# Separate PSUM banks in the front, a spaced transition to the experts, and step 0 with tanh gates

## The edit

Images 1, 2 and 3 are embedded into banks 1, 6 and 7 (before: 1, 0 and 1), the turned tokens and the keys and queries of the two dense images get different banks, and waits on those banks go. ScalarE normalises image 2 after the dense copies, and GpSimd spreads the queries of image 0 before it keeps the own tokens of image 2. The third residual of group 0 moves from tile 26 to 24, and its third norm and turn move from the experts into the front. The last group of values is copied out at the end of the front, and its inversion and normalisation run on VectorE at the start of the experts; group 1's output projection follows unit 2. In step 0, and for the two routing weights, a sigmoid is made as 0.5 + 0.5 tanh(x/2): ScalarE makes the tanh, GpSimd adds and halves it for the input and output gates, VectorE for the routing weights. The diff is cut to its core.

```diff
-    act.activation(c["w2"][:, 0, :], c["gap"][:], ACT.Sigmoid)
-    act.activation(c["w2"][:, 1, :], c["gap"][:], ACT.Sigmoid, scale=-1.0).then_inc(S["w2_ready"], 1)
+    act.activation(c["half"][:], c["gap"][:], ACT.Tanh, scale=0.5).then_inc(S["w2_ready"], 1)
...
-def third_residual(dve, keep, c, S, gr):
+def scale_residual(dve, keep, c, S, gr):
     n = 3 * gr + 1
-    dve.wait_ge(S["rstd_ready"], n + 1)
+    dve.wait_ge(S["moments_ready"], n + 1)
     for i in range(BG):
         ins = dve.scalar_tensor_tensor(c["yn"][:, i, :], c["r2"][:, i, :], c["mom"][0:NQ, n % 2, i, 0:1], keep["rows"][0:NQ, R_LN2G],
                                        ALU.subtract, ALU.mult)
     ins.then_inc(S["y_scaled"], 1)
+
+
+def third_residual(dve, keep, c, S, gr):
+    n = 3 * gr + 1
+    dve.wait_ge(S["rstd_ready"], n + 1)
     dve.wait_ge(S["y_scaled"], gr + 1)
     for i in range(BG):
...
+    dve.tensor_scalar(c["w2"][:, 0, :], c["half"][:], 0.5, 0.5, ALU.mult, ALU.add)
+    dve.tensor_scalar(c["w2"][:, 1, :], c["half"][:], -0.5, 0.5, ALU.mult, ALU.add).then_inc(S["shares_ready"], 1)
+    dve.wait_ge(S["shares_ready"], gr + 1)
...
-        turn_banks, kq_banks, v_banks = (ps[:, n * BANK:(n + 2) * BANK] for n in (2, 4, 6))
-        TURN, AV = 4 * BANK, 6 * BANK
...
+        def turn_banks(b):
+            return ps[:, 2 * BANK:4 * BANK] if b == 0 else ps[:, 0:2 * BANK]
+
+        def kq_banks(b):
+            return ps[:, 4 * BANK:6 * BANK] if b == 0 else ps[:, 2 * BANK:4 * BANK]
+
         def tokens_psum(b, t):
-            first = (0, 2 * BANK, 3 * BANK)[t] if b == 0 else (b % 2) * BANK + t * HID
+            first = (0, 2 * BANK, 3 * BANK)[t] if b == 0 else (None, 1, 6, 7)[b] * BANK + t * HID
             return ps[:, first:first + HID]
...
             keep_dense(0)
-            apply(2)
             copy_tokens(1)
             copy_values(0)
             keep_dense(1)
             copy_values(1)
+            apply(2)
             apply(3)
...
+                if n == N + 1:
+                    act.wait_ge(S["eps_ready"], 1)
+                    act.activation(s["unused"][:], s["zero"][0:1, 0:1], ACT.Gelu)
+            copy_out(act, keep, C, ps, LAST)
+            keep_turned(act, keep, C, closing_bank, 0)
...
+            spread_queries(0)
             keep_own(2)
-            spread_queries(0)
             keep_own(3)
             spread_queries(1)
...
+            pool.tensor_scalar(keep["b_half"][:], keep["b"][:], 0.5, None, ALU.mult).then_inc(C["b_half_ready"], 1)
...
+                    scale_residual(dve, keep, c, C, 0)
+                if n == 24:
                     third_residual(dve, keep, c, C, 0)
-            dve.wait_ge(loads["closing"], 16 * 8)
-            normalise(dve, B * GROUPS - 1)
+            third_norm(dve, keep, c, C, 0)
         @block.tensor
...
-                    if b >= 2:
-                        pe.wait_ge(S["tokens_read"], b - 1)
...
-                else:
-                    pe.wait_ge(S["xT_ready"], b)
-                turn_normed(b, turn_banks, 0, PLACES).then_inc(S["n1_turned"], 1)
+                turn_normed(b, turn_banks(b), 0, PLACES).then_inc(S["n1_turned"], 1)
...
+            def values_dense(b):
                 if b >= 1:
                     pe.wait_ge(S["v_ready"], b)
+                else:
+                    pe.wait_ge(S["tokens_read"], B)
                 project_values(b, v_banks, 0, NT).then_inc(S["v_psum"], 1)
...
             turn_dense(1)
+            values_dense(0)
             project_dense(1)
+            values_dense(1)
...
+            turn_tokens(pe, keep, C, closing_bank, 0, c["n2"], 2, C["n2_turned"])
+            sums(pe, keep, C, ps, LAST)
...
-        SPREAD0 = 5
-        WEIGH_LAG = (6, 2, 2, 1)
-        OUTPUT_LAG = (9, 8, 6, 4)
+        SPREAD0 = 6
+        WEIGH_LAG = (8, 2, 2, 1)
+        OUTPUT_LAG = (10, 8, 6, 4)
...
+                    e = UNITS[u][1]
+                    if UNITS[u][0] == 0 and g != GG:
+                        act.activation(gate(u, g), gate_psum(u, g), ACT.Tanh, bias=keep["b_half"][:, e, g:g + 1], scale=0.5
+                                       ).then_inc(S["gate_read"], 1)
+                    else:
+                        act.activation(gate(u, g), gate_psum(u, g), ACT.Tanh if g == GG else ACT.Sigmoid, bias=keep["b"][:, e, g:g + 1]
+                                       ).then_inc(S["gate_read"], 1)
...
-            keep_turned(act, keep, C, bank5, 0)
-            choice_weights(act, c, C, 0)
+            act.wait_ge(C["b_half_ready"], 1)
             for u in range(U):
-                if u == 1:
+                if u == 6:
                     scale_tokens(act, keep, c, C, bank7, 1)
                 gate_values(u, 0)
                 if u >= 1:
                     tanh_c(u - 1)
-                if u == 10:
+                if u == 12:
                     keep_turned(act, keep, C, bank7, 1)
                 gate_values(u, 1)
                 if u == 2:
-                    keep_routes(act, keep, C, bank6, 0)
+                    choice_weights(act, c, C, 0)
+                if u == 7:
+                    keep_routes(act, keep, C, bank5, 0)
+                    read_spread0(0)
                     gelu(act, keep, c, C, bank7, 1, 0)
                     gelu(act, keep, c, C, bank4, 1, 1)
-                if u == 10:
+                    read_spread0(1)
+                if u == 12:
                     choice_weights(act, c, C, 1)
-                if u == 12:
+                if u == 13:
                     keep_routes(act, keep, C, bank7, 1)
-                if 0 <= u - SPREAD0 < E:
+                if 2 <= u - SPREAD0 < E:
                     read_spread0(u - SPREAD0)
-                for e in due(u, 2, 3):
+                for e in due(u, 2, 2):
...
                 if st == 0:
+                    pool.tensor_scalar(gate(u, IG), gate(u, IG), 1.0, 0.5, ALU.add, ALU.mult).then_inc(S["i_ready"], 1)
+                    pool.wait_ge(S["i_ready"], u + 1)
                     pool.tensor_tensor(result(u)[1], gate(u, IG), gate(u, GG), ALU.mult).then_inc(S["c0_ready"], 1)
+                    pool.wait_ge(S["gate_read"], gates_before(u) + 3)
+                    pool.tensor_scalar(gate(u, OG), gate(u, OG), 1.0, 0.5, ALU.add, ALU.mult).then_inc(S["o_ready"], 1)
...
-                if u == 0:
-                    norm_rstd(pool, c, C, 3, NQ)
                 if u < U:
                     inputs(u)
-                if u == 1:
+                if u == 3:
+                    norm_rstd(pool, c, C, 3, NQ)
+                if u == 7:
                     mlp_residual(pool, keep, c, C, 1)
-                if u == 6:
+                if u == 9:
                     norm_rstd(pool, c, C, 4, NQ)
...
+                if UNITS[u][0] == 0:
+                    dve.wait_ge(S["o_ready"], u + 1)
...
-            third_norm(dve, keep, c, C, 0)
-            first_residual(dve, keep, c, C, bank7, 1)
-            choose_experts(dve, keep, c, C, bank6, 0)
-            first_norm(dve, c, C, 1)
-            lay_out_routes(dve, keep, c, C, 0)
+            invert(dve, keep, C, ps, LAST)
+            normalise(dve, keep, C, LAST)
             for u in range(U + 1):
                 if u >= 1:
                     hidden(u - 1)
+                if u == 1:
+                    choose_experts(dve, keep, c, C, bank5, 0)
+                if u == 2:
+                    lay_out_routes(dve, keep, c, C, 0)
+                if u == 3:
+                    first_residual(dve, keep, c, C, bank7, 1)
+                if u == 4:
+                    weigh_choices(dve, c, C, 0)
                 if u == 5:
+                    first_norm(dve, c, C, 1)
+                if u == 9:
                     second_residual(dve, c, C, bank7, 1)
-                if u == 7:
+                    scale_residual(dve, keep, c, C, 1)
+                if u == 10:
                     third_residual(dve, keep, c, C, 1)
-                if u == 8:
+                if u == 11:
                     third_norm(dve, keep, c, C, 1)
-                if u == 10:
+                if u == 12:
                     choose_experts(dve, keep, c, C, bank7, 1)
-                if u == 11:
+                if u == 13:
                     lay_out_routes(dve, keep, c, C, 1)
+                    weigh_choices(dve, c, C, 1)
                 if u in LATER:
                     forget(u)
                     cell(u)
-                for e in due(u, 1, 2):
+                for e in due(u, 1, 1):
                     choose1(e)
-                for e in due(u, 2, 3):
+                for e in due(u, 2, 2):
                     choose2(e)
                 for e in due(u, 2, -1):
...
-            project(pe, keep, C, bank7, 1)
-            turn_tokens(pe, keep, C, bank5, 0, c["n2"], 2, C["n2_turned"])
-            route(pe, keep, C, bank6, 0)
+            pe.wait_ge(C["n2T_ready"], 1)
             for u in range(U + OUTPUT_LAG[-1]):
                 if u < U:
                     unit(u)
...
```

(89 more changed lines are left out.)

55 lines of the change are left out of this document (25 added, 30 removed).

## The program it belongs to

```python
h = concatenate([tokens(x), txt], axis=1)                       # 4 images x 709 positions x 128
# attention block on n1 = layernorm(h)
logits = einsum('bhqd,bhkd->bhqk', q, k) * scale + bias
out = (softmax(logits) @ v).reshape(B, T, C) @ w_out + b_out
x = layernorm(n1 + out, ln1_g, ln1_b)
x = layernorm(x + gelu(x @ w_mlp1 + b_mlp1) @ w_mlp2 + b_mlp2, ln2_g, ln2_b)
h = h + x
# experts on n2 = layernorm(h); the scan runs over the 4 images
top_vals, top_idx = top_k(n2 @ router_w + router_b, 2)
rw = softmax(top_vals)                                          # two weights: sigmoid(gap), sigmoid(-gap)
def step(carry, xt):                                            # for each of 8 experts
    i_, f_, g_, o_ = split(xt @ Wi + h @ Wh + b, 4)
    c = sigmoid(f_) * c + sigmoid(i_) * tanh(g_)
    h = sigmoid(o_) * tanh(c)
    return (h, c), h @ Wo + bo
h = h + sum over the two chosen experts of rw * y
```

## The kernel as it stood

| what | before |
|---|---|
| time, median of 3 runs | 197.24 us |
| the profiled execution's own time | 195.39 us |
| its span on the slowest core (core 1) | 193.3 us |
| spans of the 8 cores | 191.0 to 193.3 us |
| mean granted TensorE clock of the cores | 0.956 to 0.982 |
| busy of the span: TensorE, its weight loads | 86%, 77% |
| busy of the span: VectorE, ScalarE, GpSimd | 64%, 60%, 40% |

### One profiled run, no edit

The page is one execution under the profiler, slowest core; times in us unless marked ns, Lnnn a source line. Parts: engine busy times, 40 slices in busy tenths (PEclk is TensorE's granted clock), DMA queues, the critical chain, the costliest instruction groups (busy, mean ns, idle before and its releaser), DMA issues. The chain is left out here.

```text
span 193.3 us, 4432 instructions; the slowest of 8 cores (191.0 to 193.3 us)
## 1 busy us (share of the span) xinstructions
PE 166.2 (86%) x1503; PEld 148.8 (77%) x1503; DVE 123.8 (64%) x443; ACT 115.4 (60%) x314; POOL 76.4 (40%) x164
## 2 busy tenths in 40 slices
PE   0993988677799899999895999779799999999993
PEld 0993976565777788978774899669598888999991
DVE  4006775294674778796666823786979799955343
ACT  0200318786685587659840699837488778756561
POOL 0022866762501084124132242673736355334231
PEclk9997599999999999999999559999999999999999
DMA  6999993477630369940000000000000000000000
GB/s 173 249 303 285 224 302 117 123 177 157 155 112 3 81 175 280 288 203 3 0 3 0 0 5 0 2 0 3 0 0 0 5 13 0 3 0 10 3 0 21
DMA packets 7272, 16.81 MB, mean 87 GB/s; under 512 B 1746, under 2 KB 3426, under 8 KB 6994
## 3 DMA queue, kind: packets, MB, share of 16 engines
q1 hardware_dynamic: 6290, 14.11, 26.1%
q10 hardware_dynamic: 960, 2.43, 4.3%
HBM read 13.44 MB, written 0.18 MB: 70 GB/s over the span
## 5 line engine op out<-in xcount | busy, mean ns | idle before, releaser
L1207 ACT ACTIVATE e_gate<-ps,k_b 128x181 f32<-128x181 f32 (+3 forms) x120 | 39.1, 379 | 15.9 <-PE ps L1406 14.4
L1406 PE MATMUL ps<-k_n2T,k_Wi 128*128 128x90 f32 (+1 forms) x240 | 43.9, 281 | 0.0
L1406 PEld LDWEIGHTS ps<-k_n2T,k_Wi 128*128 128x128 f32 x240 | 40.2, 205 | 0.2
L1405 PE MATMUL ps<-e_start,k_Wh 128*128 128x181 f32 (+1 forms) x128 | 33.1, 341 | 2.6 <-DVE e_start L1311 2.6
L900 PE MATMUL ps<-f_w_tok,f_shared 128*128 128x128 f32 (+5 forms) x120 | 19.2, 339 | 8.3 <-DMA f_shared<-in_patches 5.3
L900 PEld LDWEIGHTS ps<-f_w_tok,f_shared 128*128 128x128 f32 (+5 forms) x120 | 18.8, 216 | 8.5 <-DMA f_w_tok<-in_tok_W 5.2
L1266 POOL TENSOR_TENSOR e_ig<-e_gate 128x181 f32<-128x181 f32 (+2 forms) x24 | 11.4, 476 | 32.4 <-ACT e_gate L1207 32.4
L1405 PEld LDWEIGHTS ps<-e_start,k_Wh 128*128 128x128 f32 x128 | 19.3, 191 | 5.1 <-DVE e_start L1311 3.4
L656 ACT ACTIVATE f_logits<-f_logits,f_top 120x709 f32<-120x709 f32 x18 | 16.0, 890 | 11.5 <-DVE f_top L834 11.4
L1005 PE MATMUL ps<-f_kS,f_q_hi 128*120 128x512 f32 (+1 forms) x48 | 17.5, 366 | 1.3 <-DVE f_top L834 0.9
L834 DVE CUSTOM_DVE_ANT_0 f_logits<-ps,f_bias 120x709 f32<-120x709 f32 x18 | 15.9, 893 | 3.6 <-issue 3.6
(11 more groups left out here) (155 smaller groups left out, 357.6 us busy)
## 6 DMA issues: line engine op xcount, KB each, us to landing
k_Wi<-in_Wi SPq DMA_DIRECT2D x1, 2048.0 KB, 10.0
k_Wh<-in_Wh SPq DMA_DIRECT2D x1, 2048.0 KB, 16.9
f_bias<-in_bias SPq DMA_DIRECT2D x6, 332.3 KB, 15.5
f_shared<-in_patches ACTq DMA_DIRECT2D x3, 574.0 KB, 10.0
k_Wh<-in_text SPq DMA_DIRECT2D x4, 384.0 KB, 14.2
f_kS<-f_k_hi SPq DMA_DIRECT2D x8, 177.5 KB, 2.8
f_kS<-f_k_lo SPq DMA_DIRECT2D x8, 177.5 KB, 3.0
k_w_mlp<-in_w_mlp SPq DMA_DIRECT2D x2, 256.0 KB, 4.2
```

The costliest lines, as they stand in the source:

```text
L1207: act.activation(gate(u, g), gate_psum(u, g), ACT.Tanh if g == GG else ACT.Sigmoid, bias=keep["b"][:, UNITS[u][1], g:g + 1]).then_inc(S["g ...
L1405: pe.matmul(out, keep["Wh"][:, e, cols], begin(u, H), start=True, stop=False)
L1406: ins = pe.matmul(out[:, 0:x.shape[1]], keep["Wi"][:, e, cols], x, start=st == 0, stop=True)
```

## Measured

Slower: a run takes 11.8% more time than it did.

The changed kernel takes 222.07 us (median; 219.29 to 226.92), against 197.11 us of the kernel before: a ratio of 1.118, with a 95% interval of 1.113 to 1.123. The profiled execution took 220.42 us, its spans are 209.1 to 218.5 us (before: 191.0 to 193.3), and the mean granted clock of the cores fell from 0.956 to 0.982 to between 0.891 and 0.924.

A forecast was written before the change was run, and what follows sets the result against it. Two latency chains, in the front and at the transition to the gates, were taken to bound the kernel. The sum was 3 + 3.5 - 0.3 - 0.5 = 5.7 us, 197.24 to 191.5 us, between 188.0 and 195.3.

The forecast's parts named there:

- Steps 1 to 3 are paced by TensorE at full clock and keep their length, perhaps 0.5 us longer.: Recurrent steps 1 to 3: length kept, at most about 0.5 us added by the later routes of group 1.
- The strongest way to the other side: Step 0 to step 2: GpSimd delays, low clock and late routes lose 7 us against 6.5 gained, 197.8 us; slower 0.06.
- 3 us arrive at the first scores.: Front: own banks let image 0's turn come 4.3 us earlier, of which 3 us reach the first scores.
- The gates 3.5 us earlier relative to the front.: Transition: first group normed and turned inside the front, so gates start 3.5 us earlier relative to it, at about 101.
- A unit costs GpSimd 1.6 us in step 0: Step 0: two gate scalings and a product per unit, eight 12.7 us, about 14.5 with norms and fills; no gain.
- It loses two exposed table loads.: Step 0, 14.2 us before: sheds two table loads and the projection ahead, but GpSimd's scalings leave no gain in itself.

## Afterwards

### Why the prediction was wrong

The main cause of the measured outcome is one number in VectorE's program: the select that lays the start state of an expert for step 1 stands one unit ahead of its recurrent matmul, where it stood two units ahead. VectorE works in program order and issues this select behind the cell of the unit just before, so each unit of step 1 has to pass through TensorE, ScalarE, GpSimd and VectorE before the next may start. With this number alone put back, the changed kernel takes 205.5 us and not 219.9, which is about 14 of the 23 us lost; with it alone in the kernel before, that takes 215.7 us and not 196.7.

- **"Steps 1 to 3 are paced by TensorE at full clock and keep their length, perhaps 0.5 us longer."** This is the step that failed. Steps 1 and 2 grew from 49.1 to 71.3 us. The diff was read for what it moves (gates, norms, routes), and the distance between a producer and its consumer was not followed. The profile before showed it had little to spare: TensorE already waited 2.6 us on this select, in four of step 1's units (in all, times, longest):

```profile
PE ps L1405 <- DVE e_start L1311: 2.6, 4, 1.0
```

- **The strongest way to the other side (GpSimd's extra operations delay cells and fills, a low clock into step 1, late routes) was priced at 7 us lost.** It had the low clock and the late routes right, and not the select, which it didn't name. GpSimd's operations weren't what decided. Its size was wrong too: the mean span grew by 21.5 us, because a wait costs twice. TensorE waits, and then its clock can be at 0.50: of the 22.2 us that steps 1 and 2 grew by, 8.3 are idle time and 13.9 are longer busy time. With the select put back, two long waits were left, 3.8 us on the norm of images 2 and 3 and 3.5 us on their routes. Filling them with 5.4 us of useless matmuls made the kernel 6.8 us faster, 198.8 for 205.5 us. The Trainium skill, "TensorE: Matmul & The Clock Gate", section "HAM oscillation — how this bites in real kernels", tells of a matmul kernel in which each wait for data sends the clock to half, so that the next work starts slow. The trace agrees for the longer waits: on the slowest core the clock was 0.50 from 136 to 140 us after two stretches with 1.45 and 2.91 of 4 us busy. In the kernel before, whose waits on this select were 1.0 us at most, it stayed at 1.00 through steps 1 and 2.
- **"3 us arrive at the first scores."** Nothing arrived: 37.8 us on the mean core before and after. The own PSUM banks did remove the 3.04 us wait of TensorE, but VectorE still adds the tokens of the last image, for which GpSimd's sum comes at about 32 us on the slowest core, before it makes the low parts of the first image's keys; these begin at 32.2 us on the mean core, against 32.1 before. The prediction named this order and gave it too small a price. It didn't name what ends last now on six of the eight cores, the transfer of these keys.
- **"The gates 3.5 us earlier relative to the front."** Right: the gap from the last values matmul to the first gates fell from 5.3 to 1.4 us, which is 3.9 us, and 3.6 us of it show in the start of the gates.
- **"A unit costs GpSimd 1.6 us in step 0", by the 0.62 us of a tensor_scalar.** Mis-sized: the scalings take 0.28 us each, so a unit costs 0.9 us (two of 0.28 and a product of 0.34). Step 0 was still 2.9 us longer (17.0 for 14.1), mostly through the 3.80 us wait on the norm of images 2 and 3 and the clock of 0.50 behind it: with the select put back and this wait filled, step 0 took 15.1 us. With sigmoid gates and no scalings the kernel took 221.2 us, the same within the noise, so the scalings weren't what decided.
- **"It loses two exposed table loads."** Right: no load stands between the norm turn of the front and step 1, and the one load left in the experts is at 123.03, 1.28 us. The Trainium skill, "ScalarE: Activation LUTs", section "What ACT_TABLE_LOAD costs", gives about 1283 ns for a load, and the trace agrees with 1283 ns. What they were worth is shown only in the changed kernel: with sigmoids and two loads back in step 0, that step took 1.9 us more, and the time of the kernel stayed within its noise.

What is shown is the select, in both directions, and the clock behind waits, by filling. Filling the waits on the select itself, with five matmuls in each of seven units of step 1, is weaker evidence: 216.5 for 219.9 us. Putting the select back and filling the two long waits leaves 2.3 us over before (198.8 for 196.5), although the transition is 4 us better. In that kernel TensorE is busy for 51.3 us in steps 1 and 2, of which 2.7 are filling, against 45.9 before; so, by an estimate from these figures, some 2.7 us are work of images 2 and 3 that moved there and a rest of low clock. One piece is their second MLP product, which took 1.91 us in step 0 before and stands in step 1 now. Which of the moved pieces costs the 2.3 us was not separated. With the select put back, turning the routes of images 2 and 3 one unit later gained nothing (206.6 us), and turning their norm later as well gave about 1 to 2 us (204.5 us).

### What to carry to other kernels

In a pipeline of units, count for every producer how many units of work stand between it and its consumer, and read in the diff whether a number lowers that count; going from two to one made a 22 us chain of selects one of 41 us in the kernel before, and a 32 us chain one of 47 in the changed kernel. Price a TensorE wait with the clock that follows it, from the stretches of the trace. If a wait can't be removed, useless matmuls in it may be cheaper than the wait. Here 2.7 us in each of two waits of 3.8 and 3.5 us paid, and ended before the wait did; 31 us over 16 units, half of them with next to no wait, did not.

### What the runs showed of the hardware

The clock could stay at 0.50 while TensorE was busy: after the wait on the routes, core 2 of the changed kernel ran from 160 to 164 us busy for all 4.00 us at 0.50, and these windows follow (stretch, length, busy us of TensorE, its weight loads, VectorE, ScalarE and GpSimd, then the granted clock).

```profile
164.00:168.00 4.00, 3.45 (x15) 2.74 (x14) 2.12 (x8) 1.53 (x5) 0.63 (x2) 0.50 0.00 0
168.00:172.00 4.00, 4.00 (x17) 3.35 (x17) 1.21 (x3) 2.35 (x8) 1.70 (x4) 0.50 0.01 4
172.00:176.00 4.00, 4.00 (x20) 3.78 (x19) 1.65 (x5) 1.42 (x6) 1.34 (x3) 0.58 0.00 0
176.00:180.00 4.00, 4.00 (x31) 3.31 (x30) 2.69 (x8) 2.90 (x11) 1.05 (x3) 1.00 0.02 4
```

Other cores of the same execution were back at full clock sooner: the mean from 160 to 180 us was 0.99 on core 0, 0.96 on core 3 and 0.62 on core 2. The spans of the cores lie 9.4 us apart, from 209.1 us on the core with the highest mean clock (0.924) to 218.5 on the one with the lowest (0.891); those of the kernel before lie 2.3 us apart. A GpSimd tensor_scalar with two constants took 0.28 us on 128x91, against 0.52 to 0.62 us for one with a per-partition operand on 128x90.
